# A test-time memory loop rewritten with feature-major activations and full 128x128 weight blocks

## The diff under test

The loop is unrolled in full and keeps activations feature-major: 64 columns are 4 samples of 16 tokens. Two samples are stacked on the 128 partitions of a weight block, so each product is two 128x128 products, with keys, hidden states and differences block-masked. The first product of the next step is split: the part with the decayed weights Q is formed during the step, and `da0tok` times a precomputed Gram matrix of the keys is added to it in PSUM, without new weights. The momentum is gone: new weights are `alpha * P(t) - beta * P(t-1) + gradient`, in two alternating buffers. The fillers in the loop are gone (all `GAPS` are 0). VectorE writes part of the gelu derivative to PSUM (w0, z0, w1_, z1 lie in bank 7). Ahead of the loop, values are projected straight into feature-major form, and a second layout of the input (`xm`) is loaded. The diff, cut to its core (`Ps` are the two weight buffers, `TB` is 64, `L2B, L1B, L2A, L1A` number the four weight matrices):

```diff
+            for t in range(1, T):
+
+                old, new = Ps[(t - 1) % 2], Ps[t % 2]
+                pool.wait_ge(sem("Q2"), t)
+                nc.gpsimd.tensor_tensor(R[:, 0:2, :].rearrange(by_row, a=B), old[:, 0:2, :].rearrange(by_row, a=B),
+                                        mid(wide(beta2[:, t * B:(t + 1) * B], D), 2), ALU.mult).then_inc(sem("R2"), 1)
+                pool.wait_ge(sem("p10"), t)
+                pool.wait_ge(sem("p11"), t)
+                nc.gpsimd.tensor_tensor(Q[:, 2:4, :].rearrange(by_row, a=2), new[:, 2:4, :].rearrange(by_row, a=2),
+                                        mid(wide(alpha1[:, t, :], 128), 2), ALU.mult).then_inc(sem("S1"), 1)
+                pool.wait_ge(sem("S1"), t)
+                pool.wait_ge(sem("R1"), t)
+                nc.gpsimd.tensor_tensor(Q[:, 2:4, :], Q[:, 2:4, :], R[:, 2:4, :], ALU.subtract).then_inc(sem("Q1"), 1)
+                pool.wait_ge(sem("p20"), t)
+                pool.wait_ge(sem("p21"), t)
+                nc.gpsimd.tensor_tensor(Q[:, 0:2, :].rearrange(by_row, a=B), new[:, 0:2, :].rearrange(by_row, a=B),
+                                        mid(wide(alpha2[:, t * B:(t + 1) * B], D), 2), ALU.mult).then_inc(sem("S2"), 1)
+                pool.wait_ge(sem("S2"), t)
+                pool.wait_ge(sem("R2"), t)
+                nc.gpsimd.tensor_tensor(Q[:, 0:2, :], Q[:, 0:2, :], R[:, 0:2, :], ALU.subtract).then_inc(sem("Q2"), 1)
...
-                    nc.tensor.transpose(bk[:, 0, 0:128], g0tok[:, :], ident[:, :]).then_inc(sem("g0T_ps"), 1)
-                    for b in range(B):
-                        ins = nc.tensor.transpose(bk[:, 3, 256 + b * D:256 + (b + 1) * D], P[D:128, b, 0:DE], up)
-                    ins.then_inc(sem("w11T_ps"), 1)
-                    pe.wait_ge(sem("g0T"), t1)
...
+            def grad_w11(t):
+
+                pe.wait_ge(sem("h1tok"), t + 1)
+                pe.wait_ge(sem("da1tok"), t + 1)
+                pe.wait_ge(sem("dtok"), t + 1)
+                for p in range(2):
+                    ins = nc.tensor.matmul(bk[:, 5, p * 128:(p + 1) * 128], h1tokP[:, p, :], da1tok[:, :], start=True, stop=True)
...
+                for p in range(2):
+                    ins = nc.tensor.matmul(bk[:, 6, p * 128:(p + 1) * 128],
+                                           ktokP[:, t // 2, 2 * p:2 * p + 2, :].rearrange("p j d -> p (j d)"), da0tok[:, :],
+                                           start=True, stop=True)
+                ins.then_inc(sem("dw10"), 1)
...
+            for t in range(T):
+                par = t % 2
+                cs = par * TB
+                Pt = Ps[par]
+                pr = [slice(p * 128, (p + 1) * 128) for p in range(2)]
+                pc = [slice(32 * p, 32 * p + 32) for p in range(2)]
+                tc = [slice(cs + 32 * p, cs + 32 * p + 32) for p in range(2)]
...
+                else:
+                    pe.wait_ge(sem("da0"), t)
+                    ins = nc.tensor.matmul(bk[:, 0, 0:TB], da0tok[:, :], gram[:, t, :], start=False, stop=True, skip_group_check=True)
+                ins.then_inc(sem("a0"), 1)
+                nc.tensor.matmul(bk[:, 1, 0:TB], ident, kblk[:, t * TB:(t + 1) * TB], start=True, stop=False, skip_group_check=True)
+                if t:
+                    grad_w11(t - 1)
...
+                pe.wait_ge(sem("g0"), t + 1)
+                if t:
+                    pe.wait_ge(sem("p20"), t)
+                for p in range(2):
+                    ins = nc.tensor.matmul(bk[:, 1, pc[p]], Pt[:, L2A, pr[p]], g0T[par][:, tc[p]], start=False, stop=False,
+                                           skip_group_check=True)
+                ins.then_inc(sem("h1_ps"), 1)
+                for p in range(2):
+                    ins = nc.tensor.transpose(bk[:, 3, pr[p]], Pt[:, L2A, pr[p]], ident)
+                ins.then_inc(sem("w20T_ps"), 1)
+                if t:
+                    grad_w10(t - 1)
...
+                else:
+                    for k in range(1, T):
+                        n = (k - 1) // 2
+                        ins = nc.tensor.matmul(bk[:, 6 - k // 8, (k % 8) * TB:(k % 8 + 1) * TB], kblk[:, n * 128:(n + 1) * 128],
+                                               kblk[:, k * TB:(k + 1) * TB], start=True, stop=True)
...
+                pe.wait_ge(sem("h1T"), t + 1)
+                if t:
+                    pe.wait_ge(sem("p11"), t)
+                for p in range(2):
+                    ins = nc.tensor.matmul(bk[:, 2, pc[p]], Pt[:, L1B, pr[p]], h1P[par][:, p, tc[p]], start=True, stop=True)
+                ins.then_inc(sem("a1"), 1)
...
+                nc.tensor.matmul(bk[:, 1, 0:TB], ident, vneg[:, t * TB:(t + 1) * TB], start=False, stop=False, skip_group_check=True)
+                if t:
+                    pe.wait_ge(sem("p21"), t)
+                for p in range(2):
+                    nc.tensor.transpose(bk[:, 4, pr[p]], Pt[:, L2B, pr[p]], ident)
+                nc.tensor.transpose(bk[:, 4, 256:384], g0T[par], ident).then_inc(sem("g0tok_ps"), 1)
...
+                pe.wait_ge(sem("g1"), t + 1)
+                for p in range(2):
+                    ins = nc.tensor.matmul(bk[:, 1, pc[p]], Pt[:, L2B, pr[p]], g1T[par][:, tc[p]], start=False, stop=False,
+                                           skip_group_check=True)
+                ins.then_inc(sem("pred_ps"), 1)
+                pe.wait_ge(sem("w20T"), t + 1)
+                for p in range(2):
+                    nc.tensor.transpose(bk[:, 3, pr[p]], Pt[:, L1B, pr[p]], ident)
+                nc.tensor.transpose(bk[:, 3, 256:384], g1T[par], ident).then_inc(sem("g1tok_ps"), 1)
...
+                pe.wait_ge(sem("dT"), t + 1)
+                pe.wait_ge(sem("w21T"), t + 1)
+                for p in range(2):
+                    ins = nc.tensor.matmul(bk[:, 0, TB + 32 * p:TB + 32 * p + 32], W21T[:, p, :], dP[par][:, p, tc[p]], start=True,
+                                           stop=True)
+                ins.then_inc(sem("dg1_ps"), 1)
+                for p in range(2):
+                    nc.tensor.transpose(bk[:, 5, pr[p]], h1P[par][:, p, :], ident)
+                for p in range(2):
+                    ins = nc.tensor.transpose(bk[:, 5, 256 + p * 128:256 + (p + 1) * 128], dP[par][:, p, :], ident)
+                ins.then_inc(sem("dtok_ps"), 1)
...
+                pe.wait_ge(sem("da1T"), t + 1)
+                pe.wait_ge(sem("w11T"), t + 1)
+                for p in range(2):
+                    ins = nc.tensor.matmul(bk[:, 1, pc[p]], W11T[:, p, :], da1T[par][:, tc[p]], start=False, stop=True,
+                                           skip_group_check=True)
+                ins.then_inc(sem("dh1_ps"), 1)
+                pe.wait_ge(sem("g0tok"), t + 1)
+                nc.tensor.transpose(bk[:, 4, 0:128], da1T[par], ident)
+                pe.wait_ge(sem("r0"), t + 1)
+                nc.tensor.transpose(bk[:, 4, 128:256], r0P[par], ident).then_inc(sem("r0tok_ps"), 1)
+                if t + 1 < T:
+                    pe.wait_ge(sem("Q1"), t + 1)
+                    for p in range(2):
+                        c = (t + 1) * TB + 32 * p
+                        nc.tensor.matmul(bk[:, 0, pc[p]], Q[:, L1A, pr[p]], kblk[:, c:c + 32], start=(p == 0), stop=False,
+                                         skip_group_check=True)
+                if t:
...
+                pe.wait_ge(sem("dh1T"), t + 1)
+                pe.wait_ge(sem("g1tok"), t + 1)
+                for p in range(2):
+                    ins = nc.tensor.transpose(bk[:, 3, pr[p]], dh1P[par][:, p, :], ident)
+                ins.then_inc(sem("dh1tok_ps"), 1)
+                for p in range(2):
+                    ins = nc.tensor.matmul(bk[:, 2, 0:128], dh1P[par][:, p, :], W20T[:, p, :], start=(p == 0), stop=(p == 1))
+                ins.then_inc(sem("dg0_ps"), 1)
...
+                pe.wait_ge(sem("dh1tok"), t + 1)
+                nc.tensor.matmul(bk[:, 6, 0:256], g0tok[:, :], dh1tokP[:, :, :].rearrange("p a c -> p (a c)"), start=True,
+                                 stop=True).then_inc(sem("dw20"), 1)
+                pe.wait_ge(sem("dtok"), t + 1)
+                pe.wait_ge(sem("da1tok"), t + 1)
+                pe.wait_ge(sem("r0tok"), t + 1)
+                nc.tensor.matmul(bk[:, 4, 256:512], g1tok[:, :], dtokP[:, :, :].rearrange("p a c -> p (a c)"), start=True,
+                                 stop=True).then_inc(sem("dw21"), 1)
...
+            for t in range(T):
+                par = t % 2
+                own = slice(par * TB, (par + 1) * TB)
+                lr = lrtok[:, t // 2:t // 2 + 1]
+                act.wait_ge(sem("a0"), t + 1)
+                nc.scalar.activation(g0T[par][:, own], bk[:, 0, 0:TB], ACT.Gelu_apprx_tanh).then_inc(sem("g0"), 1)
+                nc.scalar.activation(q0[:, :], bk[:, 0, 0:TB], ACT.Square, scale=SQ).then_inc(sem("q0"), 1)
+                act.wait_ge(sem("w20T_ps"), t + 1)
```

(180 more changed lines are left out.)

424 lines of the change are left out of this document (138 added, 286 removed).

## The program it belongs to

```python
def _mlp(params, h):
    for w1, w2 in params:                      # w1 64x128, w2 128x64, two layers
        h = h + jax.nn.gelu(h @ w1) @ w2
    return h
...
def step(carry, x_t):
    params, mom = carry
    k = _l2norm(x_t @ Wk)
    v = x_t @ Wv
    ...                                        # lr, forget, eta: one number per sample
    g = grad_fn(params, k, v)                  # of mean((mlp(params, k) - v) ** 2)
    new_mom = eta * mom - lr * g
    new_params = params * (1.0 - forget) + new_mom
...
(paramsT, momT), _ = jax.lax.scan(step, (params0, mom0), jnp.swapaxes(x, 0, 1))
```

## Baseline

| | us |
|---|---|
| time, median of 3 runs | 822.86 (819.81 to 828.05) |
| span of the profiled execution | 836.2 |
| TensorE busy in the span | 734.4 (88%) |
| VectorE, ScalarE, GpSimd busy | 339.7, 288.9, 126.4 |
| filler matmuls of `keep_busy` on the chain that ended last | 15% of the span |
| memory loop, first product to last weight update | 29.5 to 365.4 |

### Profiler output for the unedited kernel

One profiled execution on the slowest core, in us unless ns is written; L12 is line 12 of the kernel. 1 busy time (PEld: TensorE's weight loads), 2 busy tenths in 40 slices (PEclk: granted clock), 3 DMA queues, 4 the chain that ended last, 5 costly groups with the idle time before them and its releaser, 6 DMA issues.

```text
span 836.2 us, 13956 instructions
## 1 busy us (share of the span) xinstructions
PE 734.4 (88%) x5217; PEld 396.0 (47%) x5224; DVE 339.7 (41%) x1247; ACT 288.9 (35%) x1390; POOL 126.4 (15%) x146
## 2 busy tenths in 40 slices
PE   6899999999999999998998978888888888888886
PEld 3555555656665655544333843333433333343333
DVE  4444434444434344434546053333333333333333
ACT  2322222222222222212531014444444444444443
POOL 3333333333333333410000000000000000000000
PEclk9666655565556566667999989999899999999999
DMA  7000000000000000000000000000000000000000
GB/s 259 1 1 2 2 0 0 0 0 0 0 0 0 0 0 0 0 0 1 0 1 0 1 1 1 1 1 2 1 1 1 2 1 2 2 2 1 2 1 14
DMA packets 2578, 6.30 MB, mean 8 GB/s; under 512 B 1372, under 2 KB 1953, under 8 KB 2337
## 3 DMA queue, kind: packets, MB, share of 16 engines
q1 hardware_dynamic: 2530, 5.68, 2.0%
HBM read 5.42 MB, written 0.26 MB: 7 GB/s over the span
## 4 chain that ended last, share of the span: by engine, by line
PE 60%; DVE 19%; ACT 15%; issue 6%; POOL 1%; another core or an unknown queue 0%; DVEq 0%; POOLq 0%
PE bk L311 15%; PE bk L638 10%; DVE bk L1077 6%; ACT gp L803 5%; DVE mem L1080 5%; ACT bk L804 5%; ACT bk L808 4%; PE bk L524 4%; PE bk L423 4%; PE bk L595 3%; DVE a0y L907 2%; PE bk L433 2%; PE bk L375 1%; PE bk L542 1%; DVE hv L905 1%
## 5 line engine op out<-in xcount | busy, mean ns | idle before, releaser
L654 PE MATMUL bk<-idle 128*64 128x512 bf16 x720 | 203.0, 388 | 0.0
L638 PEld LDWEIGHTS bk<-mem,lvh 65*64 65x64 f32 x1536 | 82.0, 139 | 181.8 <-DVE mem L1080 181.6
L638 PE MATMUL bk<-mem,lvh 65*64 65x4 f32 x1536 | 104.5, 208 | 59.3 <-DVE mem L1080 59.3
L311 PE MATMUL bk<-idle 128*128 128x256 bf16 x608 | 146.5, 395 | 2.2 <-POOL lrcur L258 2.2
L1077 DVE TENSOR_TENSOR_SCAN bk<-bk,gp 64x12 f32<-64x12 f32 x256 | 46.4, 181 | 146.9 <-ACT bk L804 146.9
L803 ACT ACTIVATE gp<-bk 64x8 f32<-64x8 f32 x256 | 43.8, 171 | 151.7 <-PE bk L638 151.7
L311 PEld LDWEIGHTS bk<-idle 128*128 128x128 bf16 x608 | 67.1, 129 | 42.3 <-issue 11.5
L654 PEld LDWEIGHTS bk<-idle 128*64 128x64 bf16 x720 | 61.7, 113 | 23.3 <-issue 2.0
L274 POOL TENSOR_TENSOR mem<-mem,gcur 128x1024 f32<-128x1024 f32 x16 | 30.3, 1893 | 213.1 <-DVE mem L934 212.9
L1080 DVE SCALAR_TENSOR_TENSOR mem<-og,bk 64x4 f32<-64x4 f32 x256 | 38.3, 150 | 53.7 <-ACT bk L808 53.7
L806 ACT ACTIVATE og<-bk 64x4 f32<-64x4 f32 x256 | 42.8, 167 | 6.1
(11 more groups left out here) (273 smaller groups left out, 850.3 us busy)
## 6 DMA issues: line engine op xcount, KB each, us to landing
cw<-in_cw SPq DMA_DIRECT2D x1, 3456.0 KB, 10.9
w<-in_w SPq DMA_DIRECT2D x1, 520.0 KB
w<-in_w SPq DMA_DIRECT2D x1, 512.0 KB
xs<-in_x SPq DMA_DIRECT2D x1, 256.0 KB, 2.6
out<-xs SPq DMA_DIRECT2D x1, 256.0 KB, 2.1
memw<-in_memw SPq DMA_DIRECT2D x1, 128.0 KB, 2.1
wqkv<-in_wqkv SPq DMA_DIRECT2D x1, 96.0 KB, 2.3
c1p<-in_c1p SPq DMA_DIRECT2D x1, 66.0 KB
```

The source lines that it names most:

```text
L311: nc.tensor.matmul(bk[:, bank, 0:256], idle[:, 0:128], idle[:, 128:128 + 256], start=True, stop=True)
L638: return nc.tensor.matmul(bk[row:row + D, 2 * (s // CH % 2) + k, c:c + B], lvh[:, g, :], hist[:, s, :], start=False, stop=True, skip_group ...
L654: nc.tensor.matmul(bk[0:D, 5, 0:FILL_N], idle[:, 0:D], idle[:, 128:128 + FILL_N], start=True, stop=True)
```

## On the chip

Run time went down by 22.1%.

The new kernel takes 641.8 us (640.55 to 644.43, four runs), beside 825.45 us for the old one on the same chip: ratio 0.7786, 95% interval 0.7733 to 0.784. The forecast was 691 us with a range of 645 to 730, so the direction and the place were right and the gain was too small: 131 us forecast, 184 us measured. Where a ratio is given, runs over 1.5% above the fastest of the same kernel are left out; that is one run in this document, of 764.7 us.

A forecast was written before the change was run, and what follows sets the result against it. TensorE's own queue at the low clock was taken to bound a step: 12.7 us, 203 us in all, plus 4 us for Gram products; 335 - 207 + 3 = 131 us saved, 823 becomes 691 us, range 645 to 730.

The forecast's parts named there:

- fillers, stall and per-sample products go and TensorE's queue bounds the new step: Memory loop: fillers, per-sample products and a 2.5 us VectorE stall go; TensorE's queue of 12.4 us bounds a 12.7 us step.
- a transpose: TensorE's queue in a new step: 16 transposes at 0.25 us each, 4.0 us.
- a product of 128 columns: TensorE's queue in a new step: six such products at an estimated 0.45 us, 2.7 us.
- one of 256 columns: TensorE's queue in a new step: two products of 256 columns at 0.9 us, 1.8 us.
- a pass of a narrow product: TensorE's queue in a new step: about 0.13 us a pass; 15 narrow products of two passes, 3.9 us.
- the clock stays low without fillers: Memory loop: without fillers TensorE's clock may stay low, which the sum of 12.7 us a step assumes.
- side case: Memory loop: if full products lift the clock, a step falls to 9 or 10 us and the time to about 645.
- The Gram products: First step of the loop: 4 us added for these products.
- The loop's start: Ahead of the memory loop: the loop starts some 3 us earlier.
- The base of 823 us: Whole kernel: the old time from which 131 us saved were taken to give 691.
- The way to a slower kernel: Memory loop: every operation waits in turn, queue and chain add up, GpSimd stalls return; 21.5 us a step, 835 us.

## Afterwards

### Why the direction was right and the time too long

**The main cause of the measured time.** A step of the memory loop fell from 21.0 to 8.15 us, by 12.9 us: about 9 of these are work and waits taken off the step, and 4 are TensorE's clock alone, which the forecast had left out. In the old loop the granted clock was at 0.50 of full speed (1.2 GHz) for most of the time; in the new one it is at 1.00 (2.4 GHz) from the second step on. With a pause of 9 us put into the new loop, the step behind it ran at 0.50 but for its last microsecond and took 12.13 us instead of 8.15. So the gain can be laid out step by step, each from a kernel that ran:

| loop | clock | us a step |
|---|---|---|
| old | mostly 0.50 | 21.0 |
| old, without fillers | 0.50 | 16.77 |
| old, without fillers and without VectorE's stall | 0.50 | 15.65 |
| new, step behind a pause | 0.50 | 12.13 |
| new | 1.00 | 8.15 |

The stall is that of VectorE: its operations with two operands in SBUF are held beside GpSimd's work. In this order 4.2 us are the fillers, 1.1 the stall, 3.5 all the rest of the rewrite (the new products, their order, the Gram correction, the unrolled loop), and 4.0 the clock. The order matters: with the fillers kept, taking the stall away alone was worth 6.1 us a step (14.9 us mean, 746.6 us in all). There it acts by way of the clock, which then was at 1.00 in part of the loop: at 0.50 a step took 21.76 us with the stall and 21.75 without, at 1.00 it took 12.75.

**That fillers, stall and per-sample products go and TensorE's queue bounds the new step: right at the low clock.** The prediction put TensorE's queue at 12.4 us at the low clock and a step at 12.7. The step behind the pause took 12.13, and the chain in it stays on TensorE. Its terms were near: a transpose took 0.24 us (forecast 0.25), a product of 128 columns 0.43 (0.45), one of 256 columns 0.83 (0.9); a pass of a narrow product took 0.17 instead of 0.13. At full clock the chain that ended last runs through TensorE alone for 4.4 of 8.15 us in one piece and leaves it twice.

**That the clock stays low without fillers: wrong, and this is the step that failed.** The prediction took the full clock as a side case, at 9 or 10 us a step and 645 us in all. For the old products the step held: without fillers the old loop ran at 0.50 throughout. For the new ones the full clock was the real case, and a step took 8.15 us, so the side case too was 1 to 2 us a step too dear. By the prediction's own sum 9 us a step gives 633 us, which its range, from 645 us on, left out. Against the forecast of 12.7 us the step is 4.5 us shorter, in each of 15 steps, 68 us. The profile of before had a hint and no more; windows of the old loop:

```profile
54.00:58.00 4.00, 3.50 (x35) 2.28 (x35) 3.93 (x3) 1.79 (x7) 3.92 (x3) 1.00 0.00 0
58.00:62.00 4.00, 2.64 (x16) 1.44 (x16) 2.00 (x8) 1.52 (x4) 0.82 (x4) 0.67 0.00 0
62.00:66.00 4.00, 4.00 (x25) 2.85 (x28) 0.23 (x1) 0.23 (x2) 0.00 (x0) 0.50 0.00 0
```

The clock was at 1.00 until VectorE's stall had held TensorE up for 1.9 us, to 59.4 us, and at 0.50 right behind that. But the old loop without stall and without fillers stayed at 0.50, so this hint alone does not tell what the new loop gets.

**What keeps the clock up.** One condition is shown by a run, and a second is open. Shown is that a stall of TensorE of 3 us in a step takes the full clock away: with the four tiles of the gelu derivative moved from PSUM to SBUF in the new loop and nothing else changed, four of the six VectorE operations that read two of their operands from SBUF then took 0.94 to 1.3 us instead of 0.23, each until a GpSimd operation ended, and the two others, with GpSimd idle, 0.22 and 0.23. TensorE waited 3.0 us in one piece, its clock fell to 0.50 in every step, and the kernel took 724.6 us instead of 641.8. So 5.5 us a step, 83 us, hang on where four small tiles lie. The GPSIMD Engine Reference of the Trainium skill, section "1. Specifications", says that GpSimd's SBUF interfaces are shared with VectorE, and that VectorE's instructions with two SBUF inputs contend for them. The trace agrees: the same operation took 1,254 ns beside GpSimd with two SBUF operands and 230 ns with one in PSUM. Open is what else it takes: the old products without fillers and without the stall stayed at 0.50 throughout (755.8 us), while the new ones, also without fillers, hold 1.00. The two loops differ in their products and in their waits, and no run tells these apart.

**Small terms.** The Gram products were put at 4 us in step 0; they took TensorE 6.5 us there, and that step 18.38 us. The Gram correction was not priced in the forecast: without it the kernel took 664.4 us, with 1.02 us more in most steps and the clock falling in four of them, for a reason that is not shown. The loop's start moved 2.8 us forward, as forecast (3). The base of 823 us was a median while the steps were read from a profiled execution of 836.2 us, which hid some 13 us of the miss: 836.2 less 131 is 705, 66 us above the measured span of 638.8. That the total missed its range by only 3 us is owed in part to this, and not to the steps.

**The way to a slower kernel** that the prediction named, in which queue and chain add up and stalls come back, did not occur, but half of it was one line away: with the tiles of the gelu derivative in SBUF the stalls did return, and the kernel, at 724.6 us, was still faster than the old one.

### What to carry to other kernels

Price a rewrite of a TensorE-bound loop at both levels of the clock, and let the range hold both; here the level alone was 4 us in a step of 12, and in the old loop taking away stalls and fillers did not bring the full clock. Look in the trace for VectorE operations far above the time of their size beside GpSimd work, and move one of their two SBUF operands to PSUM: in the old kernel that brought the time to 0.90 of what it was. Fillers that do not bring the clock up cost time at the low clock: taking them out brought 0.93. With the stall gone they did bring it up for part of the loop, and then they neither cost nor gained clearly: 0.90 with them, 0.91 without.

### What the runs showed of the hardware that was not expected

- TensorE busy in the record is no sign of the full clock. The windows view of the kernel before has a stretch without any idle time at 0.50, next to one with 1.7 us of idle at a mean of 0.67:

```profile
170.00:190.00 20.00, 18.29 (x147) 11.17 (x146) 9.18 (x17) 5.26 (x18) 6.84 (x7) 0.67 0.00 0
190.00:210.00 20.00, 20.00 (x135) 11.58 (x136) 8.24 (x16) 5.14 (x18) 6.83 (x7) 0.50 0.00 0
```

- The full clock came late even without a gap in TensorE's work: in the new kernel TensorE was busy at 0.50 for 20 us (26 to 46 us) before it rose, and behind the pause for 11 us.
- The same loop body with the same fillers, and with VectorE's stall taken out, ran steps of 12.75 us and of 21.75 us within one execution, by the clock alone, without settling on one.
- A VectorE operation with two SBUF operands is held until the GpSimd operation beside it ends, and the next one until the next ends: three of 128x64 elements took 1.25, 0.96 and 1.30 us beside three of GpSimd of 1.27, 1.04 and 1.26.
